# A two-phase attention and expert layer on eight cores: value matmuls of the rotary phases and the tail in two halves, 29 slots between scores and shifted scores, and side jobs in even slots

### Which function is being tuned?

```python
def layer(x, ...):                       # x: (16, 512, 128), float32
    xn = layernorm(x)                    # over the last axis, eps 1e-5
    # plain attention, 16 heads of 8, scores * 1/sqrt(8)
    q, k, v = split_heads(xn @ Wqkv.T)
    e = exp(clip(s - max(s), -50, 50)); attn = e / (sum(e) + 1e-6)
    a = merge_heads(attn @ v) @ Wout.T
    # second branch: rotary attention, then gated and routed feed-forward
    q = rope(xn @ Wq); k = rope(xn @ Wk_c @ Wk); v = xn @ Wv_c @ Wv
    sa = merge_heads(softmax(q @ k.T / sqrt(8)) @ v) @ Wo
    y = rmsnorm(xn + sa, norm1_w)
    shared = swiglu(y @ W_shared_in) @ W_shared_out
    w = top 2 of 8 experts (within the better of 2 groups), by softmax gates
    routed = sum over e of (swiglu(y @ W1_shared) @ W2_experts[e]) * w[:, e]
    f = rmsnorm(y + shared + routed, norm2_w)
    return x + a + f
```

### What was edited?

The distance between a unit's scores and its shifted scores goes from 27 to 29 slots. Value groups of the rotary phases are issued as two matmul sets of 256 columns, two slots apart, the second in the group's own slot; those in slot 256 and later, except the last, also in two halves, the second two slots later. The projections and rotation of q for batch 1 move from slots 8 and 10 to 22 and 24, those of v from 22 and 25 to 9 and 29. The transposition of the maxima moves by one slot. Every side job whose slot is 128 or more and odd moves to the next even slot, and the jobs of the other engines that are counted from it move with it. With the new distance whole value groups of the plain phases stand in slots whose remainder by four is 2, before it was 0.

```diff
--- before.py
+++ after.py
@@ -62,7 +62,7 @@
 
 
 
-SHIFT_LAG = 27
+SHIFT_LAG = 29
 
 VALUE_LAG = 5
 
@@ -86,6 +86,9 @@
 HT_AFTER, Y_AFTER = (6, 6, 6, 7), (9, 9, 9, 9)
 
 
+EVEN_FROM = B * UNITS
+
+
 def phase(a, b):
     return B * a + b
 
@@ -95,6 +98,16 @@
     return SHIFT_LAG + QUNITS * quad + QUAD * (tile + 1) + VALUE_LAG
 
 
+def value_steps(quad, tile):
+
+    at = value_slot(quad, tile)
+    if quad < B * QUADS:
+        return [(at - 2, quad, tile, slice(0, S // 2)), (at, quad, tile, slice(S // 2, S))]
+    if at >= ALL_UNITS and (quad, tile) != (PHASES * QUADS - 1, NT - 1):
+        return [(at, quad, tile, slice(0, S // 2)), (at + 2, quad, tile, slice(S // 2, S))]
+    return [(at, quad, tile, slice(0, S))]
+
+
 def heads_slot(p, gh):
 
     return value_slot(QUADS * p + 2 * gh + 1, NT - 1) + 1
@@ -108,10 +121,10 @@
 
     jobs = [(-20, "merge", 0), (-19, "xT", 0), (-18, "k_rope", 0), (-17, "k_swap", 0), (-16, "q_rope", 0),
             (-15, "q_swap", 0), (-14, "v0", 0), (-13, "v1", 0), (0, "xT", 1), (3, "k_rope", 1), (5, "k_swap", 1),
-            (8, "q_rope", 1), (10, "q_swap", 1), (22, "v0", 1), (25, "v1", 1)]
+            (9, "v0", 1), (22, "q_rope", 1), (24, "q_swap", 1), (29, "v1", 1)]
     for b in range(B):
         jobs += [(PLAIN_AT[b][0], "k_plain", b), (PLAIN_AT[b][1], "q_plain", b)]
-    jobs += [(QUNITS * n + 19, "max", n) for n in range(PHASES * QUADS)]
+    jobs += [(QUNITS * n + 20, "max", n) for n in range(PHASES * QUADS)]
     for k in range(OUTPUTS):
         p, half = min(k, PHASES - 1), k // PHASES
         jobs += [(heads_slot(p, gh) + OT_AFTER[p][gh] + half, f"oT{gh}", k) for gh in range(2)]
@@ -123,6 +136,7 @@
         jobs += [(at + DOWN_AT[b][n], f"down{n}", b) for n in range(4)]
         jobs += [(at + 31, "shared_out", b)]
         jobs += [(at + EXPERTS_AT[b][n], f"exp{n}", b) for n in range(2 * NT)]
+    jobs = [(at if at < EVEN_FROM else at + at % 2, name, k) for at, name, k in jobs]
     return sorted(jobs, key=lambda job: job[0])
 
 
@@ -203,7 +217,7 @@
 
 
 def at_slot(table, slot):
-    return [(name, k) for at, name, k in table if at == slot]
+    return [entry[1:] for entry in table if entry[0] == slot]
 
 
 def need(eng, semaphore, value):
@@ -563,13 +577,13 @@
                           kt[p % 2][row:row + ROWS, i // 2, 128 * tile:128 * tile + 128],
                           qt[p % 2][row:row + ROWS, i // 2, :], start=True, stop=True).then_inc(shifted, 1)
 
-            def value(quad, tile):
+            def value(quad, tile, part):
                 p, gh, w = quad // QUADS, quad % QUADS // 2, quad % 2
                 if p < B:
                     pe.wait_ge(weighed, QUNITS * quad + QUAD * (tile + 1))
                 else:
                     pe.wait_ge(clipped, NT * (quad - B * QUADS) + tile + 1)
-                if tile == 0:
+                if tile == 0 and part.start == 0:
                     taken(pe, "v0", p % B)
                     taken(pe, "v1", p % B)
                     if w == 0:
@@ -577,11 +591,13 @@
                         need(pe, o_copied, copies(OUTPUTS - 1 if p + 1 == PHASES else p, 0) if gh else
                              copies(p - 1, 1) if p else 0)
                 for j in range(QUAD):
-                    mm = pe.matmul(o_ps[32 * j:32 * j + 32, :],
+                    mm = pe.matmul(o_ps[32 * j:32 * j + 32, part],
                                    vt[p][:, tile, QUAD * gh + j, 16 * w:16 * w + 32],
-                                   weights[:, QUAD * (quad % 2) + j, tile, :],
-                                   start=(w == 0 and tile == 0), stop=(w == 1 and tile == NT - 1))
-                mm.then_inc(valued, 1)
+                                   weights[:, QUAD * (quad % 2) + j, tile, part],
+                                   start=(w == 0 and tile == 0 and part.start == 0),
+                                   stop=(w == 1 and tile == NT - 1 and part.stop == S))
+                if part.stop == S:
+                    mm.then_inc(valued, 1)
 
             def side(name, k):
                 n = JOB_NUMBER[name, k]
@@ -700,7 +716,7 @@
             pe.wait_ge(rows_blank, 1)
             wake(WAKE_FIRST)
             second = [(at + EXPERTS_STEP, name, k) for at, name, k in JOBS if name[:3] == "exp"]
-            values = [(value_slot(quad, tile), quad, tile) for quad in range(PHASES * QUADS) for tile in range(NT)]
+            values = [step for quad in range(PHASES * QUADS) for tile in range(NT) for step in value_steps(quad, tile)]
             for slot in range(FIRST_SLOT, END_SLOT):
                 if 0 <= slot < ALL_UNITS:
                     score(slot)
@@ -712,8 +728,8 @@
                     partner(slot + 1)
                 if 0 <= slot - SHIFT_LAG < ALL_UNITS:
                     shift(slot - SHIFT_LAG)
-                for quad, tile in at_slot(values, slot):
-                    value(quad, tile)
+                for quad, tile, part in at_slot(values, slot):
+                    value(quad, tile, part)
                 for name, k in at_slot(second, slot):
                     experts_end(name, k)
                 for name, k in at_slot(JOBS, slot):
```

### What does the profiler show before the change?

How to read it: one execution, slowest core, us unless ns; L and a number is a source line. 1 busy time by engine, 2 the same in 40 slices (tenths; PEclk the granted TensorE clock), 3 DMA queues, 4 the chain that set the end, 5 groups by cost and what they waited for, 6 DMA issues and landing times.

```text
span 317.0 us, 4583 instructions; the slowest of 8 cores (313.3 to 317.1 us)
## 1 busy us (share of the span) xinstructions
PE 273.5 (86%) x1448; PEld 84.2 (27%) x1448; DVE 240.3 (76%) x389; ACT 200.8 (63%) x425; POOL 129.7 (41%) x247
## 2 busy tenths in 40 slices
PE   6958658999998999989998999997888789998894
PEld 2422123222222232232223332232223133222212
DVE  3654957778798779848977899887999588986562
ACT  1152126678778768866765767875765276878871
POOL 4998530021100105231353148564766304545620
PEclk9986958799999999999999999999999799999999
DMA  5165006251561330520011200000000000000100
GB/s 142 51 170 159 21 1 169 65 168 33 220 152 53 98 109 1 126 77 2 0 44 60 91 19 2 1 2 3 0 4 0 1 3 2 1 2 0 37 0 33
DMA packets 12719, 16.80 MB, mean 53 GB/s; under 512 B 2156, under 2 KB 9004, under 8 KB 12556
## 3 DMA queue, kind: packets, MB, share of 16 engines
q1 hardware_dynamic: 12696, 16.52, 18.3%
HBM read 9.40 MB, written 6.82 MB: 51 GB/s over the span
## 4 chain that ended last, share of the span: by engine, by line
PE 55%; POOL 15%; DVE 12%; ACT 8%; issue 8%; DMA 1%; POOLq 0%; DVEq 0%; ACTq 0%
PE o_ps L580 14%; PE score_ps L550 12%; PE shift_ps L562 6%; DVE negmax L890 6%; ACT weights L737 5%; PE side_ps L667 5%; PE side_ps L674 5%; PE side_ps L613 3%; PE side_ps L594 2%; PE side_ps L655 2%; POOL roped L1196 2%; DVE weights L949 2%; POOL xn L1127 2%; POOL hidden L1184 2%; PE side_ps L641 1%
## 5 line engine op out<-in xcount | busy, mean ns | idle before, releaser
L890 DVE TENSOR_REDUCE negmax<-score_ps 128x1 f32<-128x512 f32 x256 | 164.0, 683 | 50.3 <-PE score_ps L550 49.4
L737 ACT ACTIVATE weights<-shift_ps 128x512 f32<-128x512 f32 x247 | 139.3, 600 | 65.4 <-PE shift_ps L562 63.9
L562 PE MATMUL shift_ps<-qt,kt 64*128 64x512 bf16 x247 | 85.9, 387 | 10.8 <-ACT weights L737 10.3
L550 PE MATMUL score_ps<-kt,qt 64*128 64x512 bf16 x256 | 85.5, 395 | 6.7 <-DVE negmax L890 5.4
L580 PE MATMUL o_ps<-weights,vt 128*32 128x512 f32 x512 | 69.2, 612 | 2.8 <-ACT o_sb L753 1.1
L949 DVE TENSOR_SCALAR weights<-weights 128x2048 f32<-128x2048 f32 x31 | 43.7, 1412 | 5.6 <-ACT weights L737 5.6
L550 PEld LDWEIGHTS score_ps<-kt,qt 64*128 64x128 bf16 x256 | 19.8, 95 | 98.4 <-DVE negmax L890 66.6
L1142 POOL CAST max_parts<-negmax 128x16 bf16<-128x16 f32 x16 | 4.0, 248 | 80.9 <-DVE negmax L890 80.8
L1196 POOL TENSOR_TENSOR roped<-roped 128x512 f32<-128x512 f32 (+2 forms) x24 | 23.0, 957 | 24.9 <-ACT roped L823 23.6
L562 PEld LDWEIGHTS shift_ps<-qt,kt 64*128 64x128 bf16 x247 | 18.9, 93 | 33.8 <-ACT weights L737 28.8
L823 ACT ACTIVATE roped<-side_ps,gate 128x128 f32<-128x128 f32 x64 | 18.3, 370 | 5.1 <-PE side_ps L674 5.1
(11 more groups left out here) (140 smaller groups left out, 281.0 us busy)
## 6 DMA issues: line engine op xcount, KB each, us to landing
kt<-k_dram SPq DMA_DIRECT2D x30, 96.0 KB, 2.5
qt<-q_dram SPq DMA_DIRECT2D x30, 96.0 KB, 2.5
w_ffn_sb<-in_w_ffn_dram SPq DMA_DIRECT2D x1, 1797.0 KB, 8.3
k_dram<-k_parts SPq DMA_DIRECT2D x8, 192.0 KB, 3.0
q_dram<-q_parts SPq DMA_DIRECT2D x8, 192.0 KB, 3.2
k_dram<-k_parts SPq DMA_DIRECT2D x8, 128.0 KB, 2.4
q_dram<-q_parts SPq DMA_DIRECT2D x8, 128.0 KB, 2.7
x_in<-in_x_dram SPq DMA_DIRECT2D x2, 256.0 KB, 4.7
```

The costliest lines, as they stand in the source:

```text
L550: pe.matmul(score_ps[:, u % SCORE_BANKS, :], qt[p % 2][row:row + ROWS, i // 2, 128 * tile:128 * tile + 128], kt[p % 2][row:row + ROWS, i / ...
L562: pe.matmul(to, kt[p % 2][row:row + ROWS, i // 2, 128 * tile:128 * tile + 128], qt[p % 2][row:row + ROWS, i // 2, :], start=True, stop=Tru ...
L737: act.activation(weights[:, QUAD * (quad % 2) + j, tile, :], shift_ring(u)[0], ACT.Exp, scale=SCALE).then_inc(weighed, 1)
L890: dve.tensor_reduce(negmax[:, n % 2, tile, i % 2, i // 2:i // 2 + 1], score_ps[:, u % SCORE_BANKS, :], AX.X, ALU.max, negate=True).then_in ...
```

### What were the times without the change?

| | |
|---|---|
| median of 3 runs | 320.35 us (319.24 to 321.52) |
| profiled execution | 319.12 us, span 317.0 us |
| cores' spans | 313.3 to 317.1 us |
| busy share of the span | TensorE 86%, VectorE 76%, ScalarE 63%, GpSimd 41% |
| stretch 40 to 45 us, the start | VectorE busy 1.85 of 5 us, TensorE 1.65 of 5 us, granted clock 0.50 |
| stretch 80 to 120 us, rotary | TensorE busy 36.36 of 40 us, VectorE 32.60, ScalarE 30.00, clock 1.00 |
| stretch 160 to 200 us, experts | TensorE busy 38.56 of 40 us, VectorE 34.08, ScalarE 28.42, clock 1.00 |
| maxima taken by VectorE | 256, 683 ns each |
| exponentials by ScalarE | 600 ns each |
| value matmuls | 512, 69.2 us busy together |

### Did it help?

Run time went up by 4.3%.

| | before | after |
|---|---|---|
| median | 320.64 us | 333.66 us (333.5 to 334.26) |
| ratio, 95% interval | | 1.0428 (1.0395 to 1.046) |
| span of the profiled execution | 317.0 us | 331.8 us |

A forecast was written before the change was run, and what follows sets the result against it. It took VectorE and ScalarE idling behind value groups to pace quiet rotary stretches and TensorE to limit expert stretches; -7, +4.5, +1 and -0.5 us summed to -2 us, from 320.35 to about 318.0 us, range 311.0 to 325.0 us.

The forecast's parts named there:

- expert groups would be slowed to 4.65 us: Plain phases: value group, second half, mix and two exponentials in sequence take 4.65 us per four slots, against 4.29 us before.
- about 13 groups: Plain phases: number of groups of four slots with an expert job taken to slow from 4.29 to 4.65 us.
- the sum for the plain phases, +4.5 us: Plain phases: +5.5 us for about 13 expert groups and two up projections, less 1 us for fewer turns elsewhere.
- this one cycle: Expert groups: 2.4 us from shift through value and second half, 1.15 us mix, 1.1 us two exponentials, together 4.65 us.
- two up projections: Batch 1, plain phases: two up projections in the same place as the expert second halves, counted within the +5.5 us.
- a small gain of 1 us: Plain phases: fewer turns between kinds of matmul elsewhere, taken as 1 us less.
- the halves shorten quiet rotary groups: Quiet rotary stretches: halved value groups cut the burst from 1.06 to about 0.55 us, a group from 2.91 to about 2.6 us.
- the total of 7 us: Rotary phases: 4 us from some 13 quiet groups plus 3 us from 19 groups with side jobs, together -7 us.
- The allowance of 0.15 us: Rotary phases: a gain of 0.15 us in each of the 19 groups with side jobs, 3 us in all.
- The rival reading: Value matmuls: halves cost TensorE, shown busy 80.9 us against 69.2 us; raised after the measurement, no chance given.
- The start and the tail: Start: batch 1's q rotation of 1.4 us moves behind VectorE's idle gap, +1 us; two more slots and halved tail, -0.5 us.

### Why was the prediction wrong?

**The main cause of the measured outcome is the rounding of the side jobs to even slots.** With it taken out, and everything else of the change left in, the kernel took 320.5 us, 0.9993 (0.9956 to 1.003) of the kernel before; with it, 333.7 us. The rounding costs 13 us, and the rest of the change is worth nothing that can be measured. Where the 13 us lie, from value group to value group, as the mean of the eight cores of the two profiled executions (differences taken before rounding, 12.6 us in all):

| from slot, to slot | with rounding, us | without, us | difference |
|---|---|---|---|
| start to 130, not rounded in either | 133.0 | 134.0 | -1.0 |
| 130 to 166, gates, up and down projections of batch 0 | 43.5 | 41.0 | +2.5 |
| 166 to 198, experts of batch 0 | 39.4 | 38.1 | +1.3 |
| 198 to 226, up and down projections of batch 1 | 40.7 | 37.2 | +3.4 |
| 226 to 258, experts of batch 1 | 42.4 | 38.1 | +4.2 |
| behind 258, the tail | 29.7 | 27.5 | +2.2 |

**That expert groups would be slowed to 4.65 us was right, but for few of them.** The prediction derived this from ScalarE's scaling of an expert result (the mix), which has to wait for value group and second half, and from two exponentials behind it. The changed kernel shows 4.64 us, with ScalarE idle for 1.39 us ahead of the mix, and with only the order of value group and second half swapped the group fell to 4.18 us and the kernel to 329.9 us, 3.8 us less. But the prediction applied the price to about 13 groups, and only four take 4.64 us; unrounded they took 4.29 us in three cases and 4.62 us in one, so that the cycle as priced is worth about 1 us in them. The other groups with an expert job take between 4.95 and 6.83 us and some of their neighbours only 3.7 us, by waits for banks that the prediction did not have.

**The step that failed most is the sum for the plain phases, +4.5 us.** It counted this one cycle and two up projections, and held the rounding otherwise for a small gain of 1 us, through fewer turns between kinds of matmul. Measured: 13 us. What was left out:

- The side banks. There are two, handed on in the order of the side jobs. Without the rounding an expert job stands in slot 235, the output projection in slot 236 and the next expert job in slot 239, and that expert job takes over the bank of the one in 235. Rounding moved the expert jobs to 236, behind the output projection, and to 240. Now the one in 240 gets the output projection's bank, while VectorE's addition that frees it stands in slot 240 too. The changed kernel's timeline (L1004 is the addition, L683 the first half of the expert job):

```profile
280.43 0.68 DVE L1004 TENSOR_TENSOR out_sb<-side_ps,out_sb 128x512 f32<-128x512 f32 x1
...
281.16 1.12 PE L683 MATMUL side_ps<-w_ffn_sb,hidden 128*128 128x512 f32 x2 [1.76 <-DVE out_sb L1004]
```

  TensorE waits 1.76 us, and the groups around it take 6.83 and 6.01 us, without the rounding 5.48 and 4.29 us. With that addition two slots earlier the second of them took 4.65 us, and the kernel 332.0 us, 1.7 us less, which is within the noise of that comparison.
- The up and down projections of batch 1. Four of the eight, two up and two down, now share a slot with a whole value group, where none did before and the prediction had counted the two up projections alone; and one of the others waits 1.16 us for ScalarE to free its bank. Slots 200 to 216 took 25.7 us on the slowest core and 22.4 us on the least affected, without the rounding 20.1 us. On the slowest core (L564 are scores, L594 a value group, L671 a down projection, L753 exponentials):

```profile
228.70 0.42 PE L564 MATMUL score_ps<-kt,qt 64*128 64x512 bf16 x1 [1.48 <-DVE negmax L906]
...
229.06 1.93 PE L594 MATMUL o_ps<-weights,vt 128*32 128x512 f32 x8
...
230.92 1.81 PE L671 MATMUL side_ps<-x1T,w_ffn_sb 128*128 128x512 f32 x2
...
233.12 0.60 ACT L753 ACTIVATE weights<-shift_ps 128x512 f32<-128x512 f32 x1 [3.33 <-PE shift_ps L576]
```

- The clock. After TensorE had waited (here 1.48 us, after gaps of 0.90 and 0.55 us in the same stretch) its granted clock fell to 1.2 GHz, 0.77 in the mean from 230 to 235 us and 0.66 from 235 to 240 us; a value group takes 1.93 us instead of 1.06 us and a down projection 1.81 us instead of 1.13 us. Joint bursts, now of 3.6 us, then starve ScalarE for 3.33 us. This did not happen on every core: on the least affected one the same value groups and projections took 1.06 and 1.13 us. The Trainium skill, "TensorE: Matmul & The Clock Gate", Part 1, describes the clock as gated to one of two rates by how busy TensorE has lately been; these durations at either level agree.

Only the rounded expert jobs gave 334.1 us and only the other rounded jobs 327.3 us, so these costs overlap and can't be listed as terms of a sum. With the jobs rounded to odd slots, where none shares a slot with a value group, the stretch behind slot 200 took 99.1 us, against 109.1 us with even slots and 97.0 us without rounding. That points to the sharing, more than to the bunching, though bank owners differ too. How the loss divides between this, the banks and the clock in the other stretches, and what makes the tail longer, stays open.

**That the halves shorten quiet rotary groups was right in size, but the total of 7 us was not.** A quiet group fell from 2.91 to 2.54 us (0.3 us had been forecast). But of the 11 groups that took 2.8 to 3.1 us before, only six fell by 0.3 us or more, and all 11 together gave 2.6 us, where 13 groups and 4 us had been taken. The allowance of 0.15 us for each of the 19 groups with side jobs, 3 us, has the wrong sign: the halves cost time in some of them, and slots 32 to 144 in all took 99.9 us with halves and 98.8 us with whole value groups. A first half stands two slots ahead of the whole group, and where a new set of heads begins, that is before ScalarE has copied the output bank that it overwrites. At slot 132 of the changed kernel (L769 is the copy):

```profile
137.37 0.59 ACT L769 ACTIVATE o_sb<-o_ps 128x512 f32<-128x512 f32 x1
138.11 0.64 PE L594 MATMUL o_ps<-weights,vt 128*32 128x256 f32 x8 [1.27 <-ACT o_sb L769]
...
140.52 1.08 PE L594 MATMUL o_ps<-weights,vt 128*32 128x256 f32 x8
```

TensorE waits 1.27 us for the copy, the clock falls (0.79 in the mean from 136 to 144 us) and slots 132 to 136 take 8.7 us (7.7 to 9.9 us over the eight cores). With every value group whole there is no such wait, the clock stays at 1.00 there and the same slots take 5.7 us. The same wait of 1.27 us stands at slots 68 and 100, where the group takes 5.28 us instead of 4.48 us. In all, value groups wait 4.2 us for copies in the changed kernel and 0.8 us with whole groups. So what the halves gain in quiet groups they lose at these copies, and the kernel with whole groups took 334.7 us, within the noise of 333.7 us.

The distance of 29 has a cost of its own at slot 112 (timeline of the changed kernel, L1182 squares, L1009 sums the squares):

```profile
121.01 1.04 POOL L1182 TENSOR_TENSOR square<-x 128x512 f32<-128x512 f32 x1
122.08 0.69 DVE L1009 TENSOR_REDUCE sums<-square 128x4 f32<-128x512 f32 x1 [2.24 <-POOL square L1182]
...
123.42 0.60 PE L564 MATMUL score_ps<-kt,qt 64*128 64x512 bf16 x1 [2.40 <-DVE negmax L906]
...
123.96 1.08 PE L594 MATMUL o_ps<-weights,vt 128*32 128x256 f32 x8
```

It moves the output projection of batch 0 from slot 106 to 108 and, with it, GpSimd's squares from 113 to 115, behind the splitting of the maxima, which stays at 113. VectorE's sum, now in slot 112, waits 2.24 us for them with the maxima behind it, TensorE 2.40 us for the maxima, and a half value group behind that takes 1.08 us instead of 0.64 us at the lower clock. Slots 112 to 120 took 6.0 us in the kernel before and 8.3 to 9.5 us on every core of every kernel with the distance of 29, also without the rounding and with whole value groups. But slots 112 to 144 took 32.1 us in the kernel before and 32.1 us with the distance of 29 and whole value groups, and 34.6 us in the changed kernel. So the lead of 2.4 us that the changed kernel has at slot 112 is lost by slot 144 through the distance and the halves together. This is a reading of traces; the distance was not changed back alone.

**The rival reading, that the halves cost TensorE, fell.** With every value group whole the kernel took 334.7 us, and with the halves but without the rounding 320.5 us, though its value matmuls are shown busy 79.1 us. Much of the added busy time is not time that TensorE lost: the matmul behind a whole group starts 1.00 us after the group, the one behind a half group 0.57 us after it, so two halves hold TensorE for 1.14 us, 0.14 us more than a whole group, while their shown durations add up to 1.28 us against 1.06 us.

**The start and the tail** were forecast at +1 and -0.5 us. Moving the projection of q showed no loss (slot 32 is reached at 53.9 us, before at 54.5 us). The tail grew by 2.1 us, all of it with the rounding, since without it the tail took 30.1 us and before 30.3 us; the halves by themselves shorten it by 1.5 us.

### What carries over to other kernels?

In a kernel whose engines each follow a fixed list of slots, a move of side work is not priced by its own duration but by what waits behind it: list, for each moved job, who owned its buffer before and who must free it, and check that the freeing step does not stand in the same slot as the next request. Where two long jobs share a slot, issue first the one whose result another engine needs; here that order alone was worth 0.46 us in each undisturbed group of four slots. A job that is cut in two starts earlier: check that the buffer it writes is free by then; here a first half waited 1.27 us for a copy. And when a distance between stages is changed, look for followers in other engines' lists that are counted from another base and so change places.

### What did the runs show of the hardware?

A gap of 2.40 us of TensorE was followed at once by matmuls at half speed (a half value group 1.08 us instead of 0.64 us), so that a wait cost more than its own length. A gap of 1.27 us at slot 132 was followed by half speed as well (a half value group 1.08 us, 2.4 us later), while gaps of the same 1.27 us at slots 68 and 100 were not (granted clock 1.00 around both). The same kernel lost clock in one stretch on some cores and not on others: slots 200 to 216 took 22.4 to 25.7 us in one execution. Over the eight cores the mean granted clock was 0.961 before and 0.947 in the changed kernel. Splitting the float32 value groups into two halves of 256 columns raised the busy time shown from 69.2 us in the kernel before to 79.1 us in the kernel without rounding, and both kernels took the same time.
